# An attention step's matmuls in another order: both score pairs, two maxima, the probability matmuls, two maxima

**Profiler page.** How to read it: one execution, slowest core, us unless ns; L and a number is a source line. 1 busy time by engine, 2 the same in 40 slices (tenths; PEclk the granted TensorE clock), 3 DMA queues, 4 the chain that set the end, 5 groups by cost and what they waited for, 6 DMA issues and landing times.

```text
span 784.1 us, 11131 instructions
## 1 busy us (share of the span) xinstructions
PE 696.5 (89%) x3168; PEld 323.4 (41%) x3169; DVE 514.0 (66%) x1018; ACT 347.5 (44%) x440; POOL 115.8 (15%) x118
## 2 busy tenths in 40 slices
PE   4899997989999999999989998997699999999993
PEld 2443363333333333333333333232464456666641
DVE  4476668688888888888888888138833144444335
ACT  2511002476666666666666666931520013333311
POOL 2005004100100101001010010006404300000054
PEclk9999668699999999999999999999869999999997
DMA  8645121712111522115221450123212334445255
GB/s 327 254 122 145 28 54 41 256 42 69 34 61 53 209 69 66 39 40 208 69 68 54 137 208 29 30 93 162 110 45 113 128 93 147 145 139 161 94 162 186
DMA packets 38763, 88.03 MB, mean 112 GB/s; under 512 B 9488, under 2 KB 10128, under 8 KB 37072
## 3 DMA queue, kind: packets, MB, share of 16 engines
q1 hardware_dynamic: 28080, 52.55, 21.4%
q0 software_dynamic: 6192, 27.00, 9.8%
q10 hardware_dynamic: 4464, 8.13, 2.8%
HBM read 55.28 MB, written 32.11 MB: 111 GB/s over the span
## 4 chain that ended last, share of the span: by engine, by line
PE 70%; DVE 17%; issue 5%; DMA 3%; POOL 3%; ACT 2%; DVEq 0%; POOLq 0%; SPq 0%; ACTq 0%
PE ps L1071 26%; PE ps L1240 16%; PE ps L1201 13%; DVE mxh L819 12%; PE ps L1226 7%; PE ps L1402 3%; PE ps L1376 2%; POOL wgu_sb L542 2%; PE ps L1396 1%; DVE tmp L915 1%; ACT rx L625 1%; DMA r<-inv_d 1%; DMA wgu_sb<-moe_d,pos 1%; PE ps L1097 1%; DVE r L752 0%
## 5 line engine op out<-in xcount | busy, mean ns | idle before, releaser
L819 DVE TENSOR_REDUCE mxh<-ps 128x1 f32<-128x512 f32 x512 | 319.1, 684 | 70.8 <-PE ps L1201 66.2
L625 ACT ACTIVATE rx<-ps 128x1024 f32<-128x1024 f32 x256 | 248.0, 1022 | 121.4 <-PE ps L1226 121.4
L1201 PE MATMUL ps<-k_ring,q_ring 48*128 48x512 f32 x512 | 181.8, 446 | 36.0 <-DVE mxh L819 31.0
L1240 PE MATMUL ps<-rx,r 128*32 128x512 f32 x1024 | 139.0, 615 | 0.8 <-ACT rx L625 0.7
L1201 PEld LDWEIGHTS ps<-k_ring,q_ring 48*128 48x128 f32 x512 | 78.1, 190 | 123.5 <-DVE mxh L819 111.2
L1226 PE MATMUL ps<-q_ring,k_ring 50*128 50x512 f32 x512 | 124.6, 460 | 3.0 <-issue 1.6
L1071 PE MATMUL ps<-r,sgu_sb 128*128 128x512 f32 x208 | 97.4, 629 | 2.0 <-ACT r L652 2.0
L1226 PEld LDWEIGHTS ps<-q_ring,k_ring 50*128 50x128 f32 x512 | 53.2, 189 | 106.4 <-ACT rx L625 91.2
L486 POOL TENSOR_TENSOR r<-r (+1 forms) x16 | 20.3, 1270 | 356.3 <-DMA r<-inv_d 356.3
L1014 DVE TENSOR_SCALAR r<-ps,mcol 128x128 f32<-128x128 f32 x124 | 42.3, 404 | 32.9 <-PE ps L1376 32.9
L1071 PEld LDWEIGHTS ps<-r,sgu_sb 128*128 128x128 f32 x208 | 41.4, 202 | 53.0 <-issue 50.6
(11 more groups left out here) (164 smaller groups left out, 495.7 us busy)
## 6 DMA issues: line engine op xcount, KB each, us to landing
r<-rows_d SPq DMA_DIRECT2D x31, 256.0 KB, 2.9
moe_d<-r ACTq DMA_DIRECT2D x31, 256.0 KB, 2.1
rows_d<-c_bc POOLq DMA_DIRECT2D x3, 2560.0 KB, 10.8
wgu_sb<-in_wmod SPq DMA_DIRECT2D x1, 4096.0 KB, 22.9
q_parts_d<-wgu_sb SPq DMA_DIRECT2D x16, 256.0 KB, 3.2
q_ring<-q_parts_d SPq DMA_DIRECT2D x32, 128.0 KB, 2.6
o_d<-r SPq DMA_DIRECT2D x16, 256.0 KB, 2.4
r<-in_wd SPq DMA_DIRECT2D x1, 4096.0 KB, 13.6
```

The lines of the kernel that those rows point to most:

```text
L625: nc.scalar.activation(probs[:, (2 * s + i) % 4, :], ps[:, 2 * i:2 * i + 2, :].rearrange("p b n -> p (b n)"), ACT.Exp, scale=DH ** -0.5).t ...
L819: V.reduce_max(mxh[:, half, at:at + 1], bank, AX).then_inc(max_read, 1)
L1201: T.matmul(bank, q_ring[rows_, par, half, i, t * P:(t + 1) * P], k_ring[rows_, par, kh * HALF:(kh + 1) * HALF], start=True, stop=True)\
L1240: last = T.matmul(ps[32 * hd:32 * hd + 32, 4, :], vg[:, par, kt, :], probs[:, (2 * s + hd % 2) % 4, (hd // 2) * HALF:(hd // 2 + 1) * HALF] ...
```

**Timings so far.**

| what | value |
|---|---|
| median of 3 runs | 786.6 us (781.39 to 786.77) |
| the profiled execution's own time | 785.64 us |
| span of the profiled execution | 784.1 us |
| TensorE (PE) busy | 696.5 us, 89% |
| VectorE (DVE) busy | 514.0 us, 66% |
| ScalarE (ACT) busy | 347.5 us, 44% |
| 250 to 480 us: PE, DVE, ACT busy of 230 | 209.03, 197.65, 152.27 us |
| 250 to 480 us: granted TensorE clock | 1.00 of full speed |

**Reference program.**

```python
q = bitnet_linear(hidden_states, q_weight, q_scale)   # k and v likewise
k = jnp.repeat(k, N_REP, axis=1)                       # 8 key/value heads, 4 query heads on each
v = jnp.repeat(v, N_REP, axis=1)
scores = jnp.einsum('bhqd,bhkd->bhqk', q, k) / np.sqrt(HEAD_DIM)
attn = jax.nn.softmax(scores, axis=-1)
out = jnp.einsum('bhqk,bhkd->bhqd', attn, v)
```

**Modification.** In each of the 16 steps of a group, both score pairs are issued first, then two slots, then the probability matmuls of the step before, then two slots. Before, a pair of slots followed each score pair, and the probability matmuls came last. The number of instructions, their operands and their waits stay the same.

```diff
                 for s in range(16):
                     score(g, par, s, 0, first)
-                    slots(2)
                     score(g, par, s, 1, first)
                     slots(2)
                     if s > 0:
                         pv(g, par, s - 1, first)
                     elif not first:
                         pv(g - 1, 1 - par, 15)
+                    slots(2)
                     if s % 8 == 3:
                         slots(1)
                 slots(len(PERIOD) - done)
```

**Predicted.** The prediction took a TensorE-VectorE loop to bound the kernel, each step falling from 2.94 to about 2.66 us. 117 x 0.28 is 33 us, less 2 gives 31 off 786.6: forecast 756 us, between 744 and 770.

**Effect.** The kernel now needs 2.9% less time.

The changed kernel took 764.0 us (median of 4 runs, 756.75 to 767.25) against 786.68 us before (median of 4 runs, 781.39 to 789.25). The ratio is 0.9707, with a 95% interval of 0.9618 to 0.9796: faster. A run that took over 1.5% longer than the fastest of its kernel, at a lower clock, is left out of a ratio; this concerns one run of the experiments, of 823.17 us.

A forecast was written before the change was run, and what follows sets the result against it.

The forecast's parts named there:

- the loop between TensorE and VectorE: In a step with full maxima, waits between the two engines bound the kernel, neither engine filling it: 2.94 us per step.
- its new form: Third maximum behind the probabilities 0.43 us, reduction 0.69, gap 0.04, second maximum 0.50, probabilities 1.00: together 2.66 us per step.
- banks fill in two portions: Probability matmuls between the two pairs of maxima let the fourth maximum find its bank free; VectorE idled about 0.46 us before.
- late scores would expose the exponentials: Score matmuls behind the second pair of maxima start late, exposing the exponentials: about 3.0 us per step, 794 us; slower 0.05.
- the gain of 31 us: Whole kernel: 33 us from the shorter steps, less 2 us, off 786.6 us.
- the number of steps: Full maxima run in 16 steps of seven groups and five of the last: 117 steps at 0.28 us, 33 us.
- only 2 us off: Deduction from the gain for extra slots, the maxima's transposes and transfers of the maximum rows, which don't shrink: 2 us.

**Why the prediction was right, and which term was too large.**

**The main cause.** The kernel became faster by 22.7 us (764.0 against 786.68); about 20 of them come from the attention's steps, which are shorter because a maximum matmul now stands right behind the probability matmuls. (A maximum matmul, or slot, fills one bank, which VectorE reduces to a row maximum.) A step with four maxima on three banks lasts as long as one loop: probability matmuls 0.99 us, then TensorE's way to the first maximum behind them, its reduction on VectorE 0.69, a gap of 0.04, and the last maximum ahead of the next probability matmuls 0.50, which overwrites the bank just read. Before, a score pair stood in that way (0.43 and then 0.28); after, the maximum comes at once (0.48). The step went from 2.94 to 2.70 us, and the six groups at the full clock throughout, 1 to 6, from 290.2 to 273.2 us.

**Shown by moving the parts one at a time.** With the probability matmuls between the maxima but the second score pair right behind them, a step stayed at 2.94 us. With the second score pair moved up and the probabilities left last, it rose to 3.17. With only one maximum moved behind the probabilities, it fell to 2.70, and the kernel took 758.39 us: the whole gain, within what can be told apart from the change itself. So neither two portions of bank filling nor score pairs side by side is the cause.

**The loop, not VectorE's rate.** The reductions take 2.48 us in a step, so 2.70 could be mistaken for VectorE's own rate with a fixed gap. With two banks in place of three, VectorE's work is the same and a step took 3.30 us: one more reduction lies in the loop. In these orders the loop holds as many reductions as a step has slots beyond the banks: one for four on three, two for four on two, and two for the five-slot steps on three banks (3.30 us). The five-slot steps on two banks bear it out with three, in 3.98 us at the full clock.

**Point by point.** The prediction said that the loop between TensorE and VectorE bounds the step, and that its new form would run from the third maximum behind the probabilities to the second maximum of the next step: both hold. Its stated reason, that banks fill in two portions, is not the cause: the probability matmuls between the maxima alone left the step at 2.94 us. It put the new loop at 2.66 us; it is 2.70, since the maximum behind the probabilities takes 0.48 us and not 0.43. It feared that late scores would expose the exponentials; that did not happen, as ScalarE is idle 0.84 us ahead of its two exponentials (1.94 us) in the step shown. The forecast was 756 us, 744 to 770; 764.0 lies inside. The loop was right, and the gain of 31 us too large. About 3 of the 22.7 us measured are more than the steps account for, so that part of the nearness is luck as far as the traces show; with 20 us alone the kernel would stand at about 767, still inside.

**The term that was too large** is the number of steps, and next to it the gain of each. The prediction took 0.28 us off each of 117 steps, 33 us; at the 0.24 that a plain step gained, 117 steps would give 28. But of the 16 steps of a group, only 11 are plain and shorten by 0.23 or 0.24. The two steps with a fifth slot took 3.29 us before and 3.30 after, since their extra slot already stood right behind the probabilities; the three beside the maxima's transposes gain 0.27 together. That makes 11 x 0.23 + 0.27 = 2.8 us, and 290.2/6 - 273.2/6 = 2.8 us was measured. Seven such groups give 20 us. The five steps of the last group, which the prediction counted too, gave nothing: the group took 33.3 us before and 33.9 after. The prediction took only 2 us off for all this. The five-slot step stood in the trace that the prediction was made from: VectorE's wait ahead of it had already fallen from 0.45 to 0.21 us there.

**What the clock adds.** In the profiled pair, 11 us of the 23.6 us between the spans were gained by the end of group 0, and 3.9 lost behind the attention. Ahead of the attention the code is the same, and the granted clock was 0.67 before and 0.91 after in one stretch of it (78 to 98 us). With four runs on each side, the interval of the ratio is about 14 us wide; that the change brings more than the 20 us of its groups is not shown. There is a hint of it: group 0 took 46.6 and 46.2 us in the two orders with a step of 2.70 us, where the clock averaged 0.90 and 0.92 from 133 to 150 us, and 52.4, 54.4 and 59.0 us in the three slower orders on three banks, where it averaged 0.53, 0.74 and 0.50. These are single traces of each.

**With the Trainium skill.** The Trainium skill, in "Perfetto Trace Analysis" (Optimization Strategy), says that the same gap repeating on the engine that should be saturated can mean too few buffers. The traces agree: VectorE waited 0.45 us in every plain step before and 0.21 after, and one bank less made it 0.73 (a fourth bank was not tried); they add that the order of TensorE's work decides how much of the missing buffer is felt. The Trainium skill, in "TensorEngine Tiling (Array Packing)" (Key Properties), says that a change of tiling mode drains TensorE. That fits with the run that had both score pairs behind the probability matmuls: the two pairs took 0.67 us, where one pair there takes 0.43, so 0.24 for the pair that follows one of its own shape. The number of such changes in a step is the same before and after, and no run here varied it alone.

**What to carry to other kernels.**

Where one engine fills banks in program order and another empties them, follow the loop of bank reuse across the in-order engine's long block: the first producer behind the block, its consumer, and the last producer ahead of the next block. Put a producer right behind the long block, with nothing ahead of it; here, moving one instruction brought as much as a new order of the whole step. Count which steps already have that form before multiplying a gain by all of them.

**What the runs showed of the hardware.**

Behind the start of group 0, TensorE's granted clock fell inside the attention in two of the experiments. In the kernels with plain steps of 2.70 to 3.17 us it was 1.00 through groups 1 to 6. With the second score pair right behind the probabilities, the last group's steps left TensorE busy 8.86 of 15 us at a clock of 1.00, and in the next 21 us it was 0.56 on average; the kernel before was busy 12.85 of 14 us at that place (500 to 514 us) and kept 1.00. The windows, of that experiment:

```profile
500.00:515.00 15.00, 8.86 (x65) 2.42 (x65) 1.41 (x6) 10.71 (x13) 1.27 (x1) 1.00 0.08 28
515.00:536.00 21.00, 16.70 (x70) 3.73 (x70) 0.25 (x1) 11.12 (x12) 1.26 (x1) 0.56 0.05 14
```

The levels are 1.2 and 2.4 GHz, and a step there went from 2.61 to 3.78 us. With two banks for the maxima the same was seen within the full groups: 3.30 us per step at the higher level, 4.76 in stretches with the lower one; in groups 4 to 6 it fell only around each group's first five-slot step (in group 4 to 0.75 on average from 405.3 to 419.2 us), where steps of 4.3, 5.0 and 4.5 us stand. A longer wait can so cost more than its own length. In the first of the two kernels, whose total was 22 us above what was expected of it, five steps at 3.78 in place of 2.61 us make 6 us of that. In the second, 43 us above, groups 1 to 3 took 17 us more than groups 4 to 6. Why the clock fell in just these stretches, and not in the first ones with the same waits, stays open.
